# The last expert layer: dense over 32 experts, or rows scattered to their eight experts

**Profiler page.** One profiled execution on the slowest core, in us unless ns is written; L12 is line 12 of the kernel. 1 busy time (PEld: TensorE's weight loads), 2 busy tenths in 40 slices (PEclk: granted clock), 3 DMA queues, 4 the chain that ended last, 5 costly groups with the idle time before them and its releaser, 6 DMA issues. The chain is left out here.

```text
span 4335.0 us, 47233 instructions
## 1 busy us (share of the span) xinstructions
PE 2983.8 (69%) x16152; PEld 2415.9 (56%) x16152; DVE 2220.6 (51%) x5111; ACT 1044.4 (24%) x1839; POOL 782.5 (18%) x653
## 2 busy tenths in 40 slices
PE   0368888864599852999942333168862499999997
PEld 0356666652355441888841222157752488888886
DVE  8366666667566451011117777222224666666665
ACT  0112222213366510222211111022211133333332
POOL 0011111110000024000030000321133233333332
PEclk9975555557799965999976666589885799999999
DMA  5000000002644104444440000555441100000001
GB/s 229 10 30 0 0 0 0 0 11 58 85 57 57 19 0 158 150 170 170 170 165 25 7 7 7 198 184 189 169 172 37 40 16 16 15 16 15 16 19 37
DMA packets 159533, 295.20 MB, mean 68 GB/s; under 512 B 59548, under 2 KB 115176, under 8 KB 145560
## 3 DMA queue, kind: packets, MB, share of 16 engines
q1 hardware_dynamic: 148632, 261.80, 19.6%
q0 software_dynamic: 10752, 31.47, 2.1%
HBM read 219.52 MB, written 73.40 MB: 68 GB/s over the span
## 5 line engine op out<-in xcount | busy, mean ns | idle before, releaser
L1648 PE MATMUL banks<-l_x_high,ms_w_high 128*128 128x512 f32 x816 | 328.4, 402 | 80.6 <-PEq L64 63.7
L1703 POOL TENSOR_TENSOR ms_hid_low<-ms_hid,ms_hid_cut 128x512 fp32r<-128x512 f32 x204 | 273.9, 1343 | 555.6 <-DVE ms_hid_cut L91 555.6
L1744 DVE SCALAR_TENSOR_TENSOR h_res<-banks,ms_comb,h_res 128x256 f32<-128x256 f32 x816 | 336.2, 474 | 0.0
L1650 PE MATMUL banks<-l_x_low,ms_w_high 128*128 128x512 f32 x816 | 325.7, 399 | 0.0
L1649 PE MATMUL banks<-l_x_high,ms_w_low 128*128 128x512 f32 x816 | 325.2, 399 | 0.0
L1724 DVE TENSOR_TENSOR ms_hid<-ms_silu,banks 128x512 f32<-128x512 f32 x204 | 140.2, 687 | 307.8 <-ACT ms_silu L1685 264.2
L1053 DVE TENSOR_REDUCE ah_max<-banks 128x1 f32<-128x640 f32 (+4 forms) x224 | 208.0, 953 | 118.0 <-PE banks L942 117.6
L1995 PE MATMUL banks<-eg_xT,eg_w 128*128 128x256 f32 x1024 | 234.1, 388 | 6.8 <-DVE eg_xT L2028 3.5
L1648 PE MATMUL banks<-ms_w_high,ms_hid_high 128*128 128x256 f32 x816 | 231.9, 284 | 1.7 <-DVE h_res L1744 1.7
L1650 PE MATMUL banks<-ms_w_low,ms_hid_high 128*128 128x256 f32 x816 | 230.7, 283 | 0.0
L1649 PE MATMUL banks<-ms_w_high,ms_hid_low 128*128 128x256 f32 x816 | 230.7, 283 | 0.0
(11 more groups left out here) (493 smaller groups left out, 6149.6 us busy)
## 6 DMA issues: line engine op xcount, KB each, us to landing
ec_w<-in_m_w SPq DMA_DIRECT2D x36, 1282.0 KB, 6.2
eg_w<-in_m_w SPq DMA_DIRECT2D x36, 1028.0 KB, 5.3
eg_w<-in_m_w SPq DMA_DIRECT2D x36, 1024.0 KB, 7.3
scr_slots<-ssm_zeros SPq DMA_DIRECT2D x5, 4096.0 KB
ec_x<-scr_slots SPq DMA_DIRECT2D x40, 512.0 KB, 6.6
ms_w<-in_m_w SPq DMA_DIRECT2D x42, 384.0 KB, 3.1
eg_x<-scr_slots SPq DMA_DIRECT2D x40, 256.0 KB, 7.0
scr_qk<-ap_parts SPq DMA_DIRECT2D x72, 128.0 KB, 2.3
```

The source lines that it names most:

```text
L1648: pe.matmul(out, ah, bh, start=first, stop=False)
L1650: return pe.matmul(out, ah, bl, start=False, stop=last)
L1703: pool.tensor_tensor(hl[:, n % 3, :], hid[:, n % 2, :], hm[:, n % 2, :], ALU.subtract).then_inc(low_ready, 1)
L1744: dve.scalar_tensor_tensor(g.h[:, c, b, :], ps[:, 4 + k % 4, 0:D], cw[:, slot, c, b:b + 1], g.h[:, c, b, :], ALU.mult, ALU.add).then_inc(y ...
```

**Timings so far.**

| what | us |
|---|---|
| median of 3 runs | 4340.74 (4336.62 to 4340.9) |
| time of the profiled execution | 4336.73 |
| its span in the profile | 4335.0 |
| first VectorE instruction of the last layer starts at | 3295.12 |
| TensorE (PE) busy, of the span | 2983.8 (69%) |
| VectorE (DVE) busy | 2220.6 (51%) |
| ScalarE (ACT) busy | 1044.4 (24%) |
| GpSimd (POOL) busy | 782.5 (18%) |
| a read of an expert number into a register of SyncE (TENSOR_LOAD) | 0.27 |

**Task.**

```python
logits = h @ gate_w.T
scores = sigmoid(logits);  sc = scores + gate_bias
# the best 4 of 8 groups by the sum of each group's top 2, then the top 8 experts in them
tki = top_k(masked, 8)[1]
tkw = take_along_axis(scores, tki);  tkw = tkw / (tkw.sum(-1) + 1e-20) * 2.5
combine = (one_hot(tki, 32) * tkw[..., None]).sum(1)
g = silu(einsum('th,eih->tei', h, w_gate))          # h: 3072 x 256, inner width 128
u = einsum('th,eih->tei', h, w_up)
routed = einsum('tei,ehi->th', g * u * combine[:, :, None], w_down)
shared = silu(h @ sh_gate.T) * (h @ sh_up.T) @ sh_down.T
return routed + shared                              # added to the residual rows
```

**Modification.**

`route_groups` and `moe_silu` go. `route_and_scatter` routes a chunk of rows at a time; GpSimd writes each tile of 128 normalised rows to DRAM eight times, once for each chosen expert, with the weights and the row's number beside it. There are 24 x 8 = 192 such scatters of 1168 bytes a row. The shared experts are done there too, with plain f32 matmuls, and all 32 experts' weights are loaded to SBUF (12.6 MB). `sparse_experts` takes 224 tiles of 128 rows, each of one expert whose number TensorE reads into a register, four tiles at a time. GpSimd adds each result to one of two accumulators in DRAM by an indirect DMA with an add. `take_sums` loads both accumulators and adds them to the residual rows. Matmuls are plain f32, in one term.

```diff
-def route_groups(nc, g):
...
-def moe_silu(nc, g, first, count, per):
...
+ME, MW, MCAP, MT = 32, D + 32 + 4, SEQ * NB + P, NC * NB * 8 + 32
+RING, YRING, NACC = 8, 4, 2
+def route_and_scatter(nc, g, s, t):
...
+                for k in range(4):
+                    sp.dma_start(t.w[:, 8 * k:8 * k + 8], g.d["m2_w"][8 * k:8 * k + 8].rearrange("e p n -> p e n")
+                                 ).then_inc(t.w_loaded, 16)
+                sp.wait_ge(zeroed, 1)
+                for k in range(NACC):
+                    acc = g.scr_acc[k]
+                    sp.dma_start(acc[0:SEQ * NB].rearrange("(m p f) n -> m p f n", p=P, f=4)[:].rearrange("m p f n -> p m (f n)"),
+                                 bc(zeros[:].unsqueeze(1), [P, SEQ * NB // P // 4, 1024])).then_inc(cleared, 16)
+                    sp.dma_start(acc[SEQ * NB:SEQ * NB + P], zeros[:, 0:D]).then_inc(cleared, 16)
+                sp.wait_ge(consts_loaded, 16 * 7)
+                sp.dma_start(g.scr_rows[ME * MCAP:ME * MCAP + P], pad[:]).then_inc(cleared, 16)
+                sp.wait_ge(pads_ready, 1)
+                for e in range(ME):
+                    at = sp.value_load(pad_row[0:1, e:e + 1], min_val=0, max_val=ME * MCAP)
+                    sp.dma_start(g.scr_rows[bass.ds(at, P)], pad[:]).then_inc(cleared, 16)
+                sp.wait_ge(cleared, 16 * (NPAD + 1 + ME))
...
+                pe.wait_ge(consts_loaded, 16 * 7)
+                rows_turned(0)
+                for c in range(NC):
+                    logits(c)
+                    if c + 1 < NC:
+                        rows_turned(c + 1)
+                    ranks(c)
+                    if c >= 1:
+                        shared(c - 1)
+                shared(NC - 1)
...
+            @block.gpsimd
+            def _(pool):
+                for c in range(NC):
+                    pool.wait_ge(placed, c + 1)
+                    for b in range(NB):
+                        for k in range(8):
+                            at = bass.IndirectOffsetOnAxis(pos[:, c * NB + b, k:k + 1], axis=0)
+                            pool.indirect_dma_start(g.scr_rows, at, t.rows[:, c * NB + b, :], None).then_inc(scattered, 16)
+                pool.wait_ge(scattered, 16 * 8 * NTT)
...
+                for c in range(NC):
+                    if c + 1 < NC:
+                        norm(c + 1)
+                    choose(c)
+                    if c >= 1:
+                        shared(c - 1)
+                shared(NC - 1)
...
+def sparse_experts(nc, g, s, t):
...
+            @block.sync
+            def _(sp):
+                sp.dma_start(e_no[:], g.d["m2_marks"][:, ME:2 * ME]).then_inc(const_loaded, 16)
+                for i in range(MT):
+                    if i >= RING:
+                        k = i - RING
+                        sp.wait_ge(added[k % NACC], 16 * (k // NACC + 1))
+                    at = sp.value_load(t.row[0:1, i:i + 1], min_val=0, max_val=ME * MCAP)
+                    sp.dma_start(x[:, i % RING], g.scr_rows[bass.ds(at, P)]).then_inc(x_loaded[i % RING], 16)
+            @block.tensor
+            def _(pe):
+                expert = {}
+                def turn_x(i):
+                    pe.wait_ge(x_loaded[i % RING], 16 * (i // RING + 1))
+                    if i >= 2:
+                        pe.wait_ge(xT_ready, i - 1)
+                    for d in range(DC):
+                        mm = pe.transpose(ps[:, i % 2, d * P:(d + 1) * P], x[:, i % RING, d * P:(d + 1) * P], g.ident[:])
+                    mm.then_inc(xT_psum, 1)
+                def gate_up(i):
+                    if i == 0:
+                        pe.wait_ge(t.w_loaded, 16 * 4)
+                    if i % 4 == 0:
+                        for k in range(i, i + 4):
+                            expert[k % 8] = pe.value_load(t.expert_no[0:1, k:k + 1], min_val=0, max_val=ME - 1)
+                    pe.wait_ge(xT_ready, i + 1)
+                    if i >= 2:
+                        pe.wait_ge(hid_ready, i - 1)
+                    for d in range(DC):
+                        w = t.w[:, bass.ds(expert[i % 8], 1), 2 * d * P:(2 * d + 2) * P].rearrange("p o n -> p (o n)")
+                        mm = pe.matmul(ps[:, 2 + i % 2, 0:2 * P], xT[:, i % 3, d], w, start=(d == 0), stop=(d == DC - 1))
+                    mm.then_inc(gu_psum, 1)
+                def turn_hidden(i):
+                    pe.wait_ge(hid_ready, i + 1)
+                    if i >= 2:
+                        pe.wait_ge(hT_ready, i - 1)
+                    pe.transpose(ps[:, 4 + i % 2, 0:P], hid[:, i % 2], g.ident[:]).then_inc(hT_psum, 1)
+                def down(i):
+                    pe.wait_ge(hT_ready, i + 1)
+                    if i >= 2:
+                        pe.wait_ge(y_ready, i - 1)
+                    w = t.w[:, bass.ds(expert[i % 8], 1), 4 * P:6 * P].rearrange("p o n -> p (o n)")
+                    pe.matmul(ps[:, 6 + i % 2, 0:D], hT[:, i % 2], w, start=True, stop=True).then_inc(y_psum, 1)
+                turn_x(0)
+                for i in range(-1, MT + 1):
+                    if i + 2 < MT:
+                        turn_x(i + 2)
+                    if i + 1 < MT:
+                        gate_up(i + 1)
+                    if 0 <= i < MT:
+                        turn_hidden(i)
+                    if i >= 1:
+                        down(i - 1)
+            @block.scalar
+            def _(act):
+                def x_to_sbuf(i):
+                    act.wait_ge(xT_psum, i + 1)
+                    if i >= 3:
+                        act.wait_ge(gu_psum, i - 2)
+                    act.activation(xT[:, i % 3].rearrange("p d n -> p (d n)"), ps[:, i % 2, 0:D], ACT.Copy).then_inc(xT_ready, 1)
+                x_to_sbuf(0)
+                for i in range(-1, MT):
+                    if i + 2 < MT:
+                        x_to_sbuf(i + 2)
+                    if i + 1 < MT:
+                        act.wait_ge(gu_psum, i + 2)
+                        if i >= 1:
+                            act.wait_ge(hid_ready, i)
+                        act.activation(silu[:, (i + 1) % 2], ps[:, 2 + (i + 1) % 2, 0:P], ACT.Silu).then_inc(silu_ready, 1)
+                    if i >= 0:
+                        act.wait_ge(hT_psum, i + 1)
+                        if i >= 2:
+                            act.wait_ge(y_psum, i - 1)
+                        act.activation(hT[:, i % 2], ps[:, 4 + i % 2, 0:P], ACT.Copy).then_inc(hT_ready, 1)
+            @block.vector
+            def _(dve):
+                dve.wait_ge(const_loaded, 16)
+                def weight(i):
+                    dve.wait_ge(x_loaded[i % RING], 16 * (i // RING + 1))
+                    if i >= 3:
+                        dve.wait_ge(hid_ready, i - 2)
+                    dve.scalar_tensor_tensor(pick[:, i % 2], e_no[:], t.expert[:, i:i + 1], x[:, i % RING, D:D + ME],
+                                             ALU.is_equal, ALU.mult).then_inc(picked, 1)
+                    dve.wait_ge(picked, i + 1)
+                    dve.tensor_reduce(wsel[:, i % 3], pick[:, i % 2], AX_X, ALU.add).then_inc(w_ready, 1)
+                def hidden(i):
+                    dve.wait_ge(silu_ready, i + 1)
+                    dve.wait_ge(w_ready, i + 1)
+                    if i >= 2:
+                        dve.wait_ge(hT_psum, i - 1)
+                    dve.scalar_tensor_tensor(hid[:, i % 2], ps[:, 2 + i % 2, P:2 * P], wsel[:, i % 3], silu[:, i % 2],
+                                             ALU.mult, ALU.mult).then_inc(hid_ready, 1)
+                def result(i):
+                    dve.wait_ge(y_psum, i + 1)
+                    if i >= YRING:
+                        k = i - YRING
+                        dve.wait_ge(added[k % NACC], 16 * (k // NACC + 1))
+                    dve.tensor_copy(y[:, i % YRING], ps[:, 6 + i % 2, 0:D]).then_inc(y_ready, 1)
+                weight(0)
+                for i in range(-1, MT + 1):
+                    if i + 2 < MT:
+                        weight(i + 2)
+                    if i + 1 < MT:
+                        hidden(i + 1)
+                    if i >= 1:
+                        result(i - 1)
+            @block.gpsimd
+            def _(pool):
+                for i in range(MT):
+                    pool.wait_ge(y_ready, i + 1)
+                    if i >= NACC:
+                        pool.wait_ge(added[i % NACC], 16 * (i // NACC))
+                    at = bass.IndirectOffsetOnAxis(x[:, i % RING, D + ME:D + ME + 1].bitcast(I32), axis=0)
+                    pool.indirect_dma_start(g.scr_acc[i % NACC], at, y[:, i % YRING], None, compute_op=ALU.add
+                                            ).then_inc(added[i % NACC], 16)
+                for k in range(NACC):
+                    pool.wait_ge(added[k], 16 * (MT // NACC))
+        u.round_end(swdge=True)
+def take_sums(nc, g):
...
+            @block.sync
+            def _(sp):
+                for c in range(NC):
+                    for k in range(NACC):
```

(229 more changed lines are left out.)

234 lines of the change are left out of this document (49 added, 185 removed).

**After the run.** The edit saved 2.6% of the run time.

The changed kernel takes 4229.63 us (median of 4 runs, 4222.29 to 4233.78), the kernel before 4340.82 us (4 runs, 4336.62 to 4343.85). The ratio is 0.9743, with a 95% interval of 0.9725 to 0.976: 2.6% faster, 111 us. The profiled execution took 4233.78 us, with a span of 4231.7 us.

A forecast was written before the change was run, and what follows sets the result against it. It took TensorE to bound the last layer before, then serial scatters and a tile loop limited by TensorE, accumulators and row ring: 3293 + 50 + 244 + 10 + 605 + 35 = 4237 us, range 4090 to 4440.

The forecast's parts named there:

- barriers: Between the scatters and the tile loop of the last layer: about 10 us.
- sums and store: After the tile loop, summing the accumulators and storing the result: about 35 us.
- the loop: 224 tiles of the chosen experts' products and scatter-adds, at 2.7 us each: 605 us in all.
- the turn of the two accumulators: Tile loop: each accumulator's add waits for its last, at least 3.7 us for two tiles, longer as adds read and write.
- the ring of eight row buffers: Tile loop: a load, four steps and an add close a loop over eight buffers, about 2.5 us a tile.
- the start: Where routing of the last layer begins: about 3293 us into the kernel.
- the lead: Routing of the first chunk, which alone stands ahead of the scatters: about 50 us.
- the scatters: 192 indirect scatters on GpSimd at 1.27 us each, 244 us, with later routing and the shared experts hidden beneath.
- its three bounds: Tile loop: TensorE at 2.4 us a tile, accumulators at least 3.7 us for two tiles, row ring about 2.5.
- TensorE's tile: Tile loop: three products of 0.38 us and three transposes of 0.29 us, 2.0 us; 2.4 us with register reads.
- The estimate of 0.4 us of reads a tile: Tile loop: TensorE's register reads cost about 0.4 us a tile, estimated from SyncE's 0.27 us.
- The strongest way to slower: Tile loop: TensorE's clock stays at half, or adds land near 7 us; a tile costs 3.6 us, ending at 4440 us.

**Why the prediction was near in time, and where its steps missed.**

**The main cause of the outcome.** A dense stretch that TensorE filled, 826 us of it at 98% busy and about 910 us with its ends, was replaced by 247 us of scatters on GpSimd in series with a 582 us loop over 224 tiles, and about 115 us of lead, barriers, sums and store. From 3288 us on, the layer went from about 1047 to about 944 us in the profiled executions. The gain is only 111 us because the loop pays 2.61 us a tile where TensorE alone needs 1.62 and GpSimd 1.86. Three waits hold each other up: the turn of the two accumulators (an add waits until the last add to the same accumulator has landed), the ring of eight row buffers (a row tile is loaded only when the add eight tiles before has landed), and TensorE's pause to read four expert numbers. Loosening all three, by four accumulators, sixteen buffers and one read a tile, took the loop from 582 to 416 us and the kernel from 4229.6 to 4078.2 us.

**The sum.** The prediction was 4237 us, against 4229.63. Its terms were off by more than their sum, in both directions: for the start 3293 us it had 5 too many, for the lead 50 and measured 45, for the scatters 244 and 247, for 10 us of barriers 23 (the first row loads, the first reads and TensorE at a granted clock of 0.55 lie there too), for the loop 605 and 582, for sums and store 35 and 46. The larger misses, +13 and +11 against -23, cancel. That the total came within 8 us is in part luck. That 2.7 us a tile was near the 2.61 measured is luck in part, too: it was set above its three bounds (2.4 us of TensorE, 1.85 of the accumulators, 2.5 of the ring) with no reason given for the difference.

**The scatters: right.** 192 indirect DMAs at 0.96 us and 0.30 us between two, read off an earlier stage's gathers, held to within 3 us, although 12.6 MB of weights and the zeros for the accumulators moved at the same time. VectorE's routing and the shared experts did hide beneath.

**TensorE's tile: over-sized.** Three products at 0.38 us and three transposes at 0.29 us were added up to 2.0 us. The trace has two matmuls for each f32 product (1344 for the 672 products), so these durations would add up to 3.1 us; but back to back the matmuls overlap, and a tile takes 1.62 us. The two errors pull against each other. The estimate of 0.4 us of reads a tile was under-sized, and it missed the form: with four reads in a row TensorE stood still for 2.1 us every fourth tile (118 us in 55 pauses), 0.53 us a tile. Together that is 2.15 us, where the prediction had 2.4.

**The add: one bound missed.** The prediction had no term for GpSimd's own time in the loop; at its price of a plain scatter that would be 1.27 us a tile. An add costs 1.86 us (1.557 and 0.30). It hid, since the turn of the accumulators was longer; but it is the floor that the loop met once the three waits were gone, at 1.864 us a tile.

**The turn and the ring: the mechanism was right, their interplay was missed.** An add that reads and writes was said to land later than the 2.7 us of a plain scatter; it landed after 3.9 us. The bound of 3.7 us for two tiles was low: two adds to one accumulator started 4.38 us apart at least. With the row buffers doubled, so that only the accumulators held, a tile took 2.46 us. The ring of eight buffers was put at 2.5 us a tile without a working; with the accumulators doubled instead, ring and pause together took 2.51 us, and no run has the ring alone. What the prediction did not see is that waits which leave 2.4 to 2.5 us a tile when one of them is taken away make 2.61 together. The account that fits the runs is that a pause of TensorE delays an add, the add delays the load of a row tile, and the ring holds too few tiles for TensorE to make it up. So single removals bring less than their joint one. Alone, four accumulators took 23 us off the loop, sixteen buffers 33 us, one read a tile 39 us; accumulators and buffers together took 117 us, all three 167 us.

**The strongest way to slower did not come.** It was a half clock for the whole loop, or an add landing near 7 us; adds landed after 3.9 us, and the granted clock was 0.91 in the loop's mean. It fell to half in 25 spells, about 104 us of the 582, and TensorE was busy for 95 us of them. An estimate from this is that the half clock cost the loop's matmuls at most about 47 us.

**The clock is not separated from the waits.** With four accumulators alone the loop's clock was 0.93, with sixteen buffers alone 0.94, with one read a tile alone 0.99, and with accumulators and buffers both doubled 1.00. So a part of the 117 us that the last two brought together may be the clock; no run changes the clock alone. It is not the whole: with one read a tile it was 0.99, and the loop still took 543.5 us.

**Four tiles at a time.** The prediction took the reads as a price a tile and gave their grouping no price. Reading one number for each tile, with nothing else changed, took 4192.84 us, 37 us less than four at a time, against a spread of 11.5 us in four runs of the changed kernel. With four accumulators and sixteen buffers the same edit took the kernel from 4134.08 to 4078.17 us, and TensorE's idle time in the loop from 87 to 8 us. Why a single read hides where four do not is not shown. What the trace shows is that each takes about 0.46 us in TensorE's queue (0.30 to load, 0.15 to form the address); that this is short enough to pass while earlier matmuls still run, and four in a row are not, is argued only.

**What to carry to other kernels.**

When a dense stage becomes a gathered one, list every loop that closes over the tiles, each with its period: the issuing engine's time for one indirect DMA, the landing of an add divided by the accumulators, the buffers' way from load to release divided by their number, and the compute engine's cycle with its pauses. If several lie close together, the pace can be above the longest of them, as 2.61 us a tile was here above the 2.4 to 2.5 us left by single removals, and a single fix may bring little: test them in pairs too. Try short register reads one at a time instead of gathered into one long pause; here this was worth 37 and 56 us.

**What the runs showed of the hardware.**

- An indirect DMA with an add takes GpSimd 1.557 us for 128 rows of 1024 bytes; a plain scatter of 128 rows of 1168 bytes 0.963 us. Plain scatters landed after 2.9 us (median), adds after 3.9 us. The Trainium skill's page "DMA: Bandwidth & Descriptors", in the section "Anatomy of one DMA — SWDGE (gpsimd) path", puts a GpSimd DMA at about 2.0 us plus its bytes divided by 436e3 (in us); an estimate by that page is 2.3 us for either size. Here the measured landings are longer, the scatters' by 0.6 us and the adds' by 1.6 us.
- A read of a register from SBUF (TENSOR_LOAD) took TensorE's queue 0.30 us and SyncE's 0.27 us (medians). The same page of the Trainium skill, "DMA: Bandwidth & Descriptors", in "Latency and other measured facts", gives such a load a floor of about 600 ns and says that the compiler unrolls by four to amortize it. Here the measurement decides: the trace shows about half of that time for the load itself, and in this kernel reading four in a row, every fourth tile, was slower than one read a tile, by 37 and by 56 us.
- A gap of TensorE can cost twice. In this timeline of the changed kernel, after a wait for a row tile (1.92 us) and a pause (2.36 us), its granted clock was at half, 1.2 instead of 2.4 GHz, and the same four matmuls took 2.07 us instead of 1.03:

```profile
3902.24 0.60 PE L1808 MATMUL banks<-me_w_all,me_hT 128*128 x2
3904.75 0.44 PE L1780 MATMUL banks<-ident,me_x 128*128 128x128 f32 x2 [1.92 <-DMA me_x<-scr_rows]
3907.55 2.07 PE L1794 MATMUL banks<-me_w_all,me_xT 128*128 x4 [2.36 <-issue]
...
3910.72 1.03 PE L1794 MATMUL banks<-me_w_all,me_xT 128*128 x4
```
